# The first mixture's results added inside the second attention, in chunks, with the layer norm factors made beside it

### What does this kernel compute?

```python
def _layernorm(x, axis=-1, eps=1e-05):
    m = jnp.mean(x, axis=axis, keepdims=True)
    v = jnp.var(x, axis=axis, keepdims=True)
    return (x - m) / jnp.sqrt(v + eps)
...
    # x is (128, 64, 128), float32: 8192 tokens of 128
    x = x + jnp.tanh(g_xattn[0]) * _L0_xattn_ref(ctx_1024, _layernorm(x, axis=-1), L0_xattn_ln1_g, L0_xattn_ln1_b, L0_xattn_ln2_g, L0_xattn_ln2_b, L0_xattn_Wq, L0_xattn_Wkv, L0_xattn_Wo)
    x = x + jnp.tanh(g_ffn[0]) * _L0_ffn_ref(_layernorm(x, axis=-1), L0_ffn_Wg, L0_ffn_bg, L0_ffn_W1, L0_ffn_b1, L0_ffn_W2, L0_ffn_b2)
    x = x + jnp.tanh(g_xattn[1]) * _L1_xattn_ref(_layernorm(x, axis=-1), ctx_1024, ctx_1024, L1_xattn_wq, L1_xattn_bq, L1_xattn_wk, L1_xattn_bk, L1_xattn_wv, L1_xattn_bv, L1_xattn_wo, L1_xattn_bo)
    x = x + jnp.tanh(g_ffn[1]) * _L1_ffn_ref(_layernorm(x, axis=-1), L1_ffn_wg, L1_ffn_w1, L1_ffn_w3, L1_ffn_w2)
    return x
```

### What does the change do?

Only chunks 0 to 3 are added in the setup stage, and only their 16 tiles get factors there. The other 12 chunks are handled in groups 0, 2, 4, 6, 8 and 10 of the attention, two chunks each. In such a group GpSimd adds pairs after the masked keys of units 0 and 3, VectorE adds to `x_sb` in units 1 and 4, takes statistics in units 2 and 5, and makes the moments of the eight tiles in units 6 and 7. In the odd group that follows GpSimd takes the root by twelve small steps in units 2 to 4, and VectorE makes `recentre` in unit 7. ScalarE waits for it before it normalises. `RowFactors`, which the first attention already used for two kinds of rows, now also takes one kind and a first chunk. The last combine, behind the second mixture, does what it did before.

```diff
-    def __init__(self, nc, sem, rows, stats, mean, rstd, tmp):
+    def __init__(self, nc, sem, rows, stats, mean, rstd, tmp, first=0):
+        kinds = len(rows)
+        self.nc, self.rows, self.kinds, self.first = nc, rows, slice(0, kinds), first
+        self.steps = 40 if kinds == 2 else 22
...
+class Combine:
...
+    def load(self, sp, g):
+        if g >= self.RING:
+            sp.wait_ge(self.summed, g - self.RING + 1)
+        for k in range(2):
+            sp.dma_start(self.pairs[g % self.RING][:, k, :, :], self.kept[:, k, TT * g:TT * (g + 1), :]).then_inc(self.pairs_in[g % self.RING], 16)
+
+    def sum(self, pool, g):
+        pool.wait_ge(self.pairs_in[g % self.RING], 32 * (g // self.RING + 1))
+        if g >= 2:
+            pool.wait_ge(self.added, g - 1)
+        self.nc.gpsimd.tensor_tensor(self.sums[g % 2][:], self.pairs[g % self.RING][:, 0, :, :], self.pairs[g % self.RING][:, 1, :, :],
+                                     ALU.add).then_inc(self.summed, 1)
+
+    def add(self, vec, g):
+        vec.wait_ge(self.summed, g + 1)
+        self.nc.vector.tensor_tensor(self.tiles(g), self.sums[g % 2][:], self.tiles(g), ALU.add).then_inc(self.added, 1)
...
+    AHEAD = 4
+    adding = Combine(nc, stack, new_sem, "m0", pairs_dram, x_sb)
+    later_factors = RowFactors(nc, sem, (x_sb,), stats, mean, rstd, tmp, first=AHEAD * TT // RowFactors.CHUNK)
+    recentred = sem("recentred")
...
-            add_on_sync(sp)
+            for g in range(AHEAD + adding.RING):
+                adding.load(sp, g)
...
-            add_on_pool(pool)
+            for g in range(AHEAD):
+                adding.sum(pool, g)
...
-            add_on_vector(vec)
+            for g in range(AHEAD):
+                adding.add(vec, g)
+                vec.wait_ge(adding.added, g + 1)
+                for t in range(TT * g, TT * (g + 1)):
+                    last = nc.vector.bn_stats(stats[:, t, :], x_sb[:, t, :])
+                last.then_inc(stats_written, 1)
+            vec.wait_ge(stats_written, AHEAD)
             factors_vector(vec)
-            nc.vector.scalar_tensor_tensor(recentre[:], mean, -1.0, rstd, ALU.mult, ALU.mult)
+            nc.vector.scalar_tensor_tensor(recentre[:, 0:early], mean[:, 0:early], -1.0, rstd[:, 0:early], ALU.mult, ALU.mult)
...
+    def added_at(g):
+
+        return AHEAD + g if g >= 0 and g % 2 == 0 and AHEAD + g < NM else None
+
+    def factors_at(g):
+
+        c = (AHEAD + g - 1) * TT // RowFactors.CHUNK
+        return c if g >= 0 and g % 2 == 1 and c * RowFactors.CHUNK < NT else None
...
                 if u == 1 and exists(g + 2, NM):
+                    if g + 2 >= AHEAD:
+                        act.wait_ge(recentred, (g + 2 - AHEAD) // 2 + 1)
                     for t in range(TT):
...
+    @block.sync
+    def _(sp):
+        for g in range(AHEAD + adding.RING, NM):
+            adding.load(sp, g)
...
+                if added_at(g) is not None and u in (0, 3):
+                    adding.sum(pool, added_at(g) + u // 3)
+                if factors_at(g) is not None and u in (2, 3, 4):
+                    later_factors.newton(nc.gpsimd, pool, factors_at(g), False, u - 2)
...
+                if added_at(g) is not None:
+                    c = added_at(g)
+                    if u in (1, 4):
+                        adding.add(vec, c + u // 4)
+                    if u in (2, 5):
+                        vec.wait_ge(adding.added, c + u // 5 + 1)
+                        for t in range(TT):
+                            later_factors.tile_stats(vec, c * TT // RowFactors.CHUNK, TT * (u // 5) + t)
+                    if u in (6, 7):
+                        later_factors.moments(vec, c * TT // RowFactors.CHUNK, u - 6)
+                if factors_at(g) is not None and u == 7:
+                    tiles = later_factors.tiles(factors_at(g))
+                    vec.wait_ge(later_factors.chain, later_factors.at(factors_at(g), 22))
+                    nc.vector.scalar_tensor_tensor(recentre[:, tiles], mean[:, tiles], -1.0, rstd[:, tiles], ALU.mult, ALU.mult).then_inc(recentred, 1)
```

More of the change, by code:

```diff
@@ L86 @@
     CHUNK = 8
-    STEPS = 40
     GUESS = 1597463007.0
-    def __init__(self, nc, sem, rows, stats, mean, rstd, tmp):
[L91 to L94, removed]
+    def __init__(self, nc, sem, rows, stats, mean, rstd, tmp, first=0):
+        kinds = len(rows)
+        self.nc, self.rows, self.kinds, self.first = nc, rows, slice(0, kinds), first
+        self.steps = 40 if kinds == 2 else 22
+        self.stats = stats.rearrange("p (k t) s -> p k t s", k=kinds)
+        self.mean, self.rstd = (a.rearrange("p (k t) -> p k t", k=kinds) for a in (mean, rstd))
+        width = kinds * self.CHUNK
+        part = [tmp[:, 0, width * i:width * (i + 1)].rearrange("p (k t) -> p k t", k=kinds) for i in range(7)]
         self.gap, self.var, self.arg, self.root, self.minus_half, self.square, self.three_halves = part
@@ L102, in tile_stats, with at @@
         tile = self.CHUNK * c + t
-        for k in range(2):
+        for k in range(len(self.rows)):
             last = self.nc.vector.bn_stats(self.stats[:, k, tile, :], self.rows[k][:, tile, :])
         last.then_inc(self.seen, 1)
+    def at(self, c, n):
+        return self.steps * (c - self.first) + n
     def link(self, queue, c, n, instruction):
         instruction.then_inc(self.chain, 1)
-        queue.wait_ge(self.chain, self.STEPS * c + n)
+        queue.wait_ge(self.chain, self.at(c, n))
     def begin(self, vec):
@@ L117, in moments @@
         if half == 0:
-            vec.wait_ge(self.seen, self.CHUNK * (c + 1))
+            vec.wait_ge(self.seen, self.CHUNK * (c - self.first + 1))
             self.link(vec, c, 1, v.tensor_tensor(mean, m_even, m_odd, ALU.add))
@@ L127, in moments @@
             self.link(vec, c, 8, v.tensor_scalar(self.arg, self.var, EPS, None, ALU.add))
-            self.guess(vec, c, 8, slice(0, 2))
+            self.guess(vec, c, 8, self.kinds)
     def guess(self, vec, c, n, kinds):
@@ L136, in newton @@
     def newton(self, engine, queue, c, again, part):
-        kinds, n = (slice(0, 1), 27) if again else (slice(0, 2), 10)
+        kinds, n = (slice(0, 1), 27) if again else (self.kinds, 10)
         n += 4 * part
@@ L141, in newton @@
         to = self.rstd[:, :, self.tiles(c)] if part == 2 and not again else root
-        queue.wait_ge(self.chain, self.STEPS * c + n)
+        queue.wait_ge(self.chain, self.at(c, n))
         self.link(queue, c, n + 1, engine.tensor_tensor(square, root, root, ALU.mult))
         self.link(queue, c, n + 2, engine.tensor_tensor(square, square, minus_half, ALU.mult))
-        if c == 0 and part == 0 and not again:
+        if c == self.first and part == 0 and not again:
             queue.wait_ge(self.const_done, 1)
@@ L152, in again @@
         arg, var = self.arg[:, 0:1, :], self.var[:, 0:1, :]
-        vec.wait_ge(self.chain, self.STEPS * c + 22)
+        vec.wait_ge(self.chain, self.at(c, 22))
         self.link(vec, c, 23, v.tensor_tensor(arg, once, once, ALU.mult))
@@ L160, in finish @@
         once = self.rstd[:, 0:1, self.tiles(c)]
-        vec.wait_ge(self.chain, self.STEPS * c + 39)
+        vec.wait_ge(self.chain, self.at(c, 39))
         self.link(vec, c, 40, self.nc.vector.tensor_tensor(once, once, self.root[:, 0:1, :], ALU.mult))
@@ L1220, in steps @@
                     if (g + 2) % 4 == 0:
-                        vec.wait_ge(row_factors.chain, RowFactors.STEPS * ((g + 2) // 4 + 1))
+                        vec.wait_ge(row_factors.chain, row_factors.at((g + 2) // 4, 40))
                     for kind, (rows, behind) in enumerate(((ctx_sb, NT), (x_sb, 0))):
@@ L1743, in _ @@
             pool.wait_ge(scattered[i], 32 * ((NB - 1 - i) // 4 + 1))
-def combine_parts(nc, stack, new_sem, tag, out_dram, x_sb, stats, out):
+class Combine:
     RING = 4
[L1753 to L1795, removed]
@@ L1798, in combine, with __init__ @@
-def combine(nc, stack, new_sem, tag, out_dram, x_sb, stats, out):
-    on_sync, on_pool, on_vector, on_scalar = combine_parts(nc, stack, new_sem, tag, out_dram, x_sb, stats, out)
+    def __init__(self, nc, stack, new_sem, tag, out_dram, x_sb):
+        self.nc, self.x_sb = nc, x_sb
+        self.pairs = [stack.enter_context(nc.sbuf_tensor(f"{tag}c_pairs{i}", [P, 2, TT, D], F32)) for i in range(self.RING)]
+        self.sums = [stack.enter_context(nc.sbuf_tensor(f"{tag}c_sums{i}", [P, TT, D], F32)) for i in range(2)]
+        self.pairs_in = [new_sem(f"{tag}c_pairs_in{i}") for i in range(self.RING)]
+        self.summed, self.added = new_sem(f"{tag}c_summed"), new_sem(f"{tag}c_added")
+        self.kept = out_dram.rearrange("(k t p) d -> p k t d", k=2, p=P)
@@ new lines, in tiles @@
+    def tiles(self, g):
+        return self.x_sb[:, TT * g:TT * (g + 1), :]
+    def load(self, sp, g):
[9 more added lines that the diff above has]
+                                     ALU.add).then_inc(self.summed, 1)
@@ L1800, in combine, with last_combine @@
```

(29 more changed lines are left out.)

### What did one profiled run look like?

How to read it: one execution, slowest core, us unless ns; L and a number is a source line. 1 busy time by engine, 2 the same in 40 slices (tenths; PEclk the granted TensorE clock), 3 DMA queues, 4 the chain that set the end, 5 groups by cost and what they waited for, 6 DMA issues and landing times. The chain is left out here.

```text
span 2151.3 us, 46881 instructions
## 1 busy us (share of the span) xinstructions
PE 1846.9 (86%) x14121; PEld 1701.4 (79%) x14121; DVE 1445.0 (67%) x3714; ACT 1511.0 (70%) x4578; POOL 1151.8 (54%) x1426
## 2 busy tenths in 40 slices
PE   4999999999999999997179999099999998549990
PEld 3899999999999999996179999067777776449990
DVE  4688888887777777776334444658777777537762
ACT  2788888888888888885068887077767775337770
POOL 3443446555463635454635556533466666547774
PEclk7899999999999999999589999589999999669995
DMA  4996000000000000000188775600000000148878
GB/s 116 308 313 176 2 2 15 8 10 12 8 15 4 19 2 17 5 14 14 35 267 286 227 228 156 156 1 1 7 19 21 21 20 21 38 143 252 252 227 235
DMA packets 135950, 197.48 MB, mean 92 GB/s; under 512 B 17375, under 2 KB 102774, under 8 KB 131521
## 3 DMA queue, kind: packets, MB, share of 16 engines
q1 hardware_dynamic: 105472, 153.24, 25.0%
q0 software_dynamic: 17664, 33.88, 4.6%
q10 hardware_dynamic: 12608, 7.87, 1.2%
HBM read 119.68 MB, written 81.28 MB: 93 GB/s over the span
## 5 line engine op out<-in xcount | busy, mean ns | idle before, releaser
L1290 POOL TENSOR_TENSOR a_probs<-a_exps,a_rsums 128x512 f32<-128x512 f32 x256 | 266.5, 1041 | 367.5 <-DVE a_rsums L1176 324.5
L1149 ACT ACTIVATE a_exps<-a_p_scores,a_negmax 128x128 f32<-128x128 f32 x1024 | 364.9, 378 | 6.4 <-DVE a_negmax L1180 6.3
L488 POOL DMA_INDIRECT rows_dram<-a_r_payload,a_r_slots x256 | 257.2, 1005 | 81.1 <-issue 55.2
L1034 PE MATMUL a_p_scores<-a_kvT,a_queries 128*128 128x128 f32 x2048 | 270.9, 275 | 0.0
L1034 PEld LDWEIGHTS a_p_scores<-a_kvT,a_queries 128*128 128x128 f32 x2048 | 252.1, 192 | 0.0
L2160 POOL TENSOR_TENSOR a_key_heads<-a_keys,a_head_mask 128x512 f32<-128x512 f32 x128 | 133.1, 1040 | 181.9 <-PE a_p_scores L1968 169.4
L1185 DVE TENSOR_TENSOR a_probsT_lo<-a_p_probsT,a_probsT_hi 128x512 fp32r<-128x512 f32 x256 | 176.6, 690 | 67.1 <-ACT a_probsT_hi L1134 64.8
L1149 ACT ACTIVATION_READ_ACCUMULATOR a_exps<-a_p_scores,a_negmax 128x1 f32 x1024 | 221.3, 216 | 0.0
L1735 POOL DMA_INDIRECT pairs_dram<-m0x_result,m0x_targets x142 | 143.2, 1009 | 132.1 <-ACT m0x_result L1678 57.2
L1192 DVE TENSOR_TENSOR a_attended_lo<-a_p_attended,a_attended_hi 128x512 fp32r<-128x512 f32 x256 | 176.5, 690 | 53.9 <-ACT a_attended_hi L1141 53.2
L1141 ACT CAST a_attended_hi<-a_p_attended 128x512 fp32r<-128x512 f32 x256 | 151.2, 591 | 82.7 <-PE a_p_attended L993 71.9
(11 more groups left out here) (339 smaller groups left out, 5721.7 us busy)
## 6 DMA issues: line engine op xcount, KB each, us to landing
m0x_weights<-m_weights_dram SPq DMA_DIRECT2D x71, 514.0 KB
rows_dram<-a_r_payload SPq DMA_DIRECT2D x32, 1040.0 KB, 26.8
m1x_weights<-m_weights_dram SPq DMA_DIRECT2D x71, 384.0 KB
m0x_rows<-rows_dram SPq DMA_DIRECT2D x71, 130.0 KB
m1x_rows<-rows_dram SPq DMA_DIRECT2D x71, 130.0 KB
m0c_pairs<-pairs_dram SPq DMA_DIRECT2D x32, 256.0 KB
m1c_pairs<-pairs_dram SPq DMA_DIRECT2D x32, 256.0 KB, 6.1
x_sb<-in_x_dram SPq DMA_DIRECT2D x8, 512.0 KB
```

The lines of the kernel that those rows point to most:

```text
L488: pool.indirect_dma_start(out=self.rows_dram, out_offset=bass.IndirectOffsetOnAxis(ap=self.slots(h)[:, t, k:k + 1], axis=0), in_=self.payl ...
L1034: last = nc.tensor.matmul(p_scores[u % 2][:, i, :], queries[:, 4 * half + i, b, :, :], kvT[j][:, b, :, :], start=True, stop=True)
L1149: last = nc.scalar.activation(exps[u % 2][:, i, :], p_scores[u % 2][:, i, :], ACT.Exp, bias=negmax[u % 2][:, i:i + 1], accum_out=sums[u % ...
L1290: nc.gpsimd.tensor_tensor(probs[us % 2][:], exps[us % 2][:], rsums[us % 2][:].unsqueeze(2).broadcast_to([P, 4, P]), ALU.mult).then_inc(pro ...
```

### How long did it take before?

| | |
|---|---|
| median of three runs | 2151.99 us |
| the profiled execution, its own time | 2153.06 us |
| its span | 2151.3 us |
| busy over the span, PE | 1846.9 us (86%) |
| busy over the span, VectorE (DVE) | 1445.0 us (67%) |
| busy over the span, ScalarE (ACT) | 1511.0 us (70%) |
| busy over the span, GpSimd (POOL) | 1151.8 us (54%) |
| setup stage, by its first instructions | from 1353.5 us |
| second attention, by its first instructions | from 1394.7 us |

### What was predicted before the run?

VectorE was taken to bound the setup stage and attention stretches from group 4 on. 2152.0 us, less 24.6 saved, plus 18 given back (12 own work, 4 collisions, 2 recentring and early pushes), gives 2145.4 us, range 2136 to 2154.

### Faster or slower?

The kernel needs nearly the same time, 0.33% more.

The changed kernel took 2159.23 us (median of 6 runs, 2150.93 to 2164.94) against 2151.25 us before (6 runs beside and ahead of it): ratio 1.0033, 95% interval 1.0019 to 1.0048, so 0.33% slower. The range of the prediction ended at 2154 us. Two things are to be kept in mind: the times of the changed kernel spread over 14 us, and the execution that left the trace is the fastest of the six, 2150.93 us. Both are faster than the median.

The account below looks back on a forecast made before the run.

Parts of the forecast that it names:

- 24.6 us were forecast: Setup stage: 23.9 us for chunks 4 to 15 leave, and factors and recentring for fewer columns save 0.7 us.
- VectorE, not TensorE, sets the pace: Attention from group 4 on: around even groups' ends VectorE runs without pause, 6.46 and 6.50 of 7 us; TensorE has gaps.
- the work in the early groups: Attention's early groups: TensorE has no gap, VectorE is busy 14.4 of 20 us, so additions cost next to nothing.
- 18 us were forecast in all: Attention: work coming back, 12 us VectorE's own, 4 us collisions, 2 us recentring and pushes in groups 0 to 3.
- one collision with GpSimd per pair of groups: Attention: a small operation takes 0.90 instead of 0.17 us, once in each of six pairs, 4 us allowed.
- the strongest way to the other side: Attention: GpSimd late with masked keys, VectorE's small steps stretched, 4 to 5 us per pair; slower by over 0.2%: 0.15.
- VectorE's own work: Groups 4, 6, 8, 10: half the new statistics, 0.87 us, and ten small steps, 2.0 us; 2.9 us each, 12 together.
- 2 us for everything: Attention: recentring and the pushes in groups 0 to 3 together get 2 us.

Follow-up runs that it names:

- a second trace: The changed kernel again, nothing edited: 2159.17 us (8 runs), ratio to before 1.0036; the trace is of an execution of 2157.55 us.

### Why was the prediction wrong?

**What was right.** The setup stage ahead of the second attention lost its 12 chunks and took 16.4 us instead of 41.1: 24.8 us less, in a second trace 23.9, where 24.6 us were forecast. It was also right that VectorE, not TensorE, sets the pace in large parts of groups 4 to 12: TensorE's time idle until VectorE has made `heads` grew there from 8.8 to 15.9 us. And the work in the early groups cost little: the first three intervals grew by 2.6 us together, in the second trace by 4.3.

**The main cause.** The attention gave back more than the stage saved. From group 1 to group 12 it took 324.0 us (a second trace: 328.7) instead of 298.6, so 25 to 30 us more, and 1.0 to 1.5 us were lost ahead of it; 18 us were forecast in all. Behind group 12 some 3.4 us came back in both traces. The kernel ended at 2159.2 us, 8 us above the one before; the two traces are of faster runs (2150.9 and 2157.6 us), so the last microseconds of the median stand in neither. The loss arises because VectorE is occupied for 31 us longer in groups 4 to 12, 201.4 us against 170.4: an estimated 19 us of added work and 13 us by which its small steps are stretched. TensorE then waits for VectorE in single pauses of 1.9 to 2.3 us where the longest was 1.16 us before, and a stretch at half clock follows each of them. Both sorts of pause have their own source: with the later statistics and moments left out those of 1.93 us are down to 1.16 us, and with the root steps moved those of 2.1 to 2.3 us are down to 1.1 to 1.3 us.

**Step that failed: one collision with GpSimd per pair of groups, 4 us in all.** The prediction knew that a small VectorE step takes 0.90 instead of 0.17 us when it falls on a GpSimd operation, and took that as the price. That step of 0.90 us fell on a single GpSimd operation with 2.24 us of idle time ahead of it. Twelve root steps in three units, with 0.80 us before each following scatter, took GpSimd's pauses away, and steps then waited through more than one operation: 2.53 and 1.82 us in one group, 1.78 and 2.58 us in another run. Small steps took 18.4 us beyond 0.2 us in groups 4 to 12, 5.0 us before, so 13 us more, where the forecast had some 3 us for these four pairs. With the same root steps on GpSimd three units later, and the recentring moved behind them, the kernel took 2148.4 us, 10.7 us less; the small steps then took 11.5 us beyond 0.2 us, and TensorE's wait for VectorE fell from 15.9 to 10.6 us. The clearest interval is the one from group 11 to 12: with three VectorE steps more and no addition or statistics in it, it took 30.6 us instead of 26.8, and with the root steps moved 26.8 again.

The prediction named half of this as the strongest way to the other side, small steps that are stretched more often by a GpSimd that falls behind, but gave a slower kernel a chance of 0.15. The other half of that rival did not come: TensorE waited for the masked keys for 0.4 us in all in the whole attention. Its figure was also added up wrongly: 4 to 5 us more in each of six pairs are 24 to 30 us, and half of that on top of 2145.4 us is 2157 to 2160 us, not 2156. The measured 2159.2 us lies there.

It is not GpSimd's load as such. With the root steps on VectorE, in units where VectorE had pauses, the kernel took 2161.5 us, and with eleven of the twelve left out 2153.9 us.

**Term that came out too small: VectorE's own work.** The forecast had 12 us for it in groups 4 to 11, as 2.9 us in each of four pairs, and left the statistics and additions of the other intervals out. With the later statistics and moments of all six pairs left out the kernel took 2145.7 us, 13.4 us less, although the long steps (2.57 us) were still there. That this is near 12 us is in part luck: in the traces only 4.9 to 7.9 us of it lie in groups 4 to 12, and 4.1 to 6.3 us ahead of them, where the forecast had 2 us for everything.

**Term that was missing: the clock.** In groups 4 to 12 the granted clock of TensorE fell from 0.99 to 0.92, 34 us more at 1.2 in place of 2.4 GHz. Equal stretches of one kernel differ by 1.65 us for each 3.4 us at the lower level (28.39 and 30.04 us, 31.45 and 33.10 us), so this can be worth up to 17 us of the 23 to 26 lost there. It can be less: with the root steps moved, two like intervals took 31.88 us with 10.2 us at half clock and 31.45 us with 3.4 us. It is not a third cause beside the other two: each of the eight stretches at half clock follows a pause of TensorE, seven of them a pause that ends with VectorE's `heads`. The Trainium skill, TensorE: Matmul & The Clock Gate, section "HAM oscillation — how this bites in real kernels", describes a kernel that loses its clock by waits that come back in every round. There the waits are for a DMA; the rows here agree in the pattern, with waits for VectorE: one stretch at half clock in eight intervals before, one in every interval after. The spread of one and the same kernel goes with the clock too, 2150.9 us at a mean clock of 0.929 and 2164.9 us at 0.924, though which of the two brings the other the runs do not tell. With TensorE's transposes done twice in its gaps the mean clock rose from 0.926 to 0.9305, and the time did not rise but was 2155.5 us. Its interval touches that of the changed kernel, and the small steps were stretched less as well (11.5 us for 18.4), so this neither proves nor sizes the term. In its trace TensorE had no pause over 1.33 us in these groups and yet 37.5 us at half clock, so long pauses are one way to lose the clock here, not the only one.

**What stays open.** How the loss divides between work, collisions and clock: leaving out the statistics and moments gives 13.4 us, moving the root steps 10.7 us, each with its share of the clock in it, and they can't be added. Why moving the root steps gave more than leaving eleven of them out (2148.4 and 2153.9 us, with ranges that overlap). And what GpSimd's twelve sums cost: they too fill its pauses, and no run moves them or leaves them out.

### What carries over to other kernels?

Work that is moved from a stage of its own into a pipelined one must be priced by the busiest engine of the units it lands in, and units with small pauses don't count as free. Between VectorE and GpSimd ask not only how long an operation is, but whether the other engine still pauses between its own: the pauses are what the small steps slip through. And where TensorE has gaps but is near its limit, ask which of them a change makes longer, and count what the half clock can add behind each.

### What did the runs show of the hardware that was not expected?

- A VectorE step of 128x8 elements, 0.17 us alone, took up to 2.69 us, through a whole bias addition (1.27 us) and the keys behind it (1.04 us) of GpSimd. One of 2.46 us came without any root step on GpSimd.
- In groups 4 to 12 of all traces together TensorE had 28 pauses of 1.92 to 2.29 us, and a stretch at half clock followed each. It also lost the clock without them: with its transposes done twice it was at half clock for 37.5 us, with no pause over 1.33 us.
- GpSimd's indirect DMA began 0.80 us after a small root step, but 0.16 us after the keys of 128x512.
- The same kernel on the same chip varied by 18 us in ten runs (2140.92 to 2159.27 us, root steps moved), with mean clocks of 0.931 and 0.925. The kernel before varied by 12.5 us in 29 runs (2146.52 to 2159.04 us).
